# Fused attention and ternary FFN: other PSUM banks and another order of work in the last attention head

## The diff under test

The last head's scores take four banks (3, 5, 7, 4) in turn rather than three; the projection takes one bank (2) rather than two, and so waits for the add of the block before rather than the one before that. The last head's accumulators are banks 0 and 6 in turn rather than 6 and 0, and its first block no longer waits for ScalarE's copy of the head before. All four scores of a block come in a row ahead of the values product. In the last block, `project_last` of rows 10 and 11 and the last values product come ahead of the second half of the projection. On VectorE the last `recip` moves from behind block 0's add to behind block 2's, and the four `normalise_rest` from blocks 4 to 7 to blocks 6 to 9.

```diff
-        pv_last = [bank(6), bank(0)]
-        py = [bank(2), bank(3)]
-        pl = [bank(1)] * (3 * TG) + [bank(4), bank(5), bank(7), bank(6)]
+        pv_last = [bank(0), bank(6)]
+        py = bank(2)
+        pb_last = [bank(3), bank(5), bank(7), bank(4)]
+        pl = [bank(1)] * (3 * TG - 1) + [bank(0), bank(4), bank(5), bank(7), bank(3)]
...
+        REST_AT = 6
...
         def ring_bank(k, i, last):
+            if last:
+                return pb_last[i % len(pb_last)]
             return pb[(TURNS * k + i) % len(pb)]
...
-            eng.wait_ge(s_e, NE * h + i - len(pb) + 1)
+            eng.wait_ge(s_e, NE * h + i - len(pb_last) + 1)
...
-            if k0 == 0:
-                eng.wait_ge(s_o, h + max(0, c - 1))
+            if k0 == 0 and c:
+                eng.wait_ge(s_o, h + c - 1)
...
-                wait(eng, s_yd, n - 1)
+                wait(eng, s_yd, n)
...
-            if m < 3 * TG:
+            if m < 3 * TG - 1:
                 wait(eng, s_ld2, m)
...
             for n in range(NBLK):
-                for j in range(2):
+                for j in range(NCH):
                     last_chunk(eng, NCH * n + j)
                 if n:
                     pv_block(eng, n - 1)
                 else:
                     for x in range(2):
                         pv_half(eng, NH - 2, NBLK - 1, x)
-                for j in range(2, NCH):
-                    last_chunk(eng, NCH * n + j)
-                for j in range(2):
-                    project(eng, n, j)
-                for m in last_at(n):
-                    project_last(eng, m)
-            pv_block(eng, NBLK - 1)
-            for m in last_at(NBLK):
+                project(eng, n, 0)
+                if n == NBLK - 1:
+                    for m in last_at(n) + last_at(NBLK)[:1]:
+                        project_last(eng, m)
+                    pv_block(eng, n)
+                project(eng, n, 1)
+                if n < NBLK - 1:
+                    for m in last_at(n):
+                        project_last(eng, m)
+            for m in last_at(NBLK)[1:]:
                 project_last(eng, m)
...
             for n in range(NBLK):
+                if n == NBLK - 1:
+                    for m in last_at(n) + last_at(NBLK)[:1]:
+                        add_last(m, n)
+                        lasts += 1
                 add_y(n, lasts)
-                if n == 0:
+                if n == 2:
                     recip(2)
-                if NCH <= n < 2 * NCH:
-                    normalise_rest(n - NCH)
-                for m in last_at(n):
-                    add_last(m, n + 1)
-                    lasts += 1
-            for m in last_at(NBLK):
+                if REST_AT <= n < REST_AT + NCH:
+                    normalise_rest(n - REST_AT)
+                if n < NBLK - 1:
+                    for m in last_at(n):
+                        add_last(m, n + 1)
+                        lasts += 1
+            for m in last_at(NBLK)[1:]:
                 add_last(m, NBLK)
```

More of the change, by code:

```diff
@@ L475, in project @@
                 rows = HR if g >= NCH and k else P
-                mm = eng.matmul(py[n % 2][:, j * C:(j + 1) * C], o_parts(g, k)[0:rows, a, t * P:(t + 1) * P],
+                mm = eng.matmul(py[:, j * C:(j + 1) * C], o_parts(g, k)[0:rows, a, t * P:(t + 1) * P],
                                 wop[0:rows, b, k, :], start=(m == 0), stop=(m == len(terms) - 1))
@@ L948, in add_y @@
                 wait(dve, s_ld2, lasts)
-                dve.scalar_tensor_tensor(out=r, in0=py[n % 2].rearrange("p (t c) -> p t c", c=C), scalar=yun[:, 0:1], in1=r,
+                dve.scalar_tensor_tensor(out=r, in0=py.rearrange("p (t c) -> p t c", c=C), scalar=yun[:, 0:1], in1=r,
                                          op0=ALU.mult, op1=ALU.add).then_inc(s_yd, 1)
```

## What the kernel has to compute

```
def attention(x):                       # N, L, C = 2, 2048, 256; H, D = 16, 16
    z = layernorm(x, ln1_g, ln1_b)
    q, _, v = split(z @ w_in.T + b_in, 3)
    k = q
    scores = einsum('nhld,nhsd->nhls', heads(q), heads(k)) / sqrt(D)
    out = einsum('nhls,nhsd->nhld', softmax(scores), heads(v))
    return merge(out) @ w_out.T + b_out

def ffn(x):
    return gelu(x @ ternary(W1).T + b1) @ ternary(W2).T + b2

xn = plain_layernorm(x)
return x + attention(xn) + ffn(xn)
```

## Where the time went without the edit

| what | value |
|---|---|
| median of 3 runs | 1402.43 us |
| the profiled execution, its own time | 1403.4 us |
| its span in the trace | 1401.6 us |
| busy: TensorE, VectorE, ScalarE | 98%, 95%, 88% |
| mean granted TensorE clock | 0.994 |
| last head: first values product of its stretch (line 385) | starts at 1337.74 us |
| VectorE's wait for the sums (line 935), and the start of that reciprocal | 7.6 us, 1348.91 us |
| one late block: scores, values, scores, projection, last row | 0.32, 0.99, 0.32, 1.42, 0.43 us |
| last add of `add_last` on VectorE (line 968), start and length | 1398.99, 0.48 us |

### Its profile

One profiled execution on the slowest core, in us unless ns is written; L12 is line 12 of the kernel. 1 busy time (PEld: TensorE's weight loads), 2 busy tenths in 40 slices (PEclk: granted clock), 3 DMA queues, 4 the chain that ended last, 5 costly groups with the idle time before them and its releaser, 6 DMA issues.

```text
span 1401.6 us, 32162 instructions
## 1 busy us (share of the span) xinstructions
PE 1368.6 (98%) x13350; PEld 468.3 (33%) x13350; DVE 1328.5 (95%) x1396; ACT 1238.4 (88%) x2244; POOL 141.5 (10%) x351
## 2 busy tenths in 40 slices
PE   6999999999999999999999999999999999999999
PEld 4656643222222222222222222222222222222244
DVE  6898999999999999999999999999999999999934
ACT  5564638999999999999999999999999999999965
POOL 2101034000000000000000000000222200002200
PEclk8999999999999999999999999999999999999999
DMA  6012000000010000001000101011121100012122
GB/s 238 27 39 64 31 18 2 32 33 33 33 33 33 32 33 33 33 33 33 33 33 32 33 32 35 29 35 37 57 65 57 50 32 33 32 35 62 40 106 81
DMA packets 33916, 61.75 MB, mean 44 GB/s; under 512 B 11392, under 2 KB 16928, under 8 KB 33514
## 3 DMA queue, kind: packets, MB, share of 16 engines
q1 hardware_dynamic: 33194, 58.04, 12.3%
q10 hardware_dynamic: 576, 1.65, 0.3%
HBM read 41.29 MB, written 16.77 MB: 41 GB/s over the span
## 4 chain that ended last, share of the span: by engine, by line
DVE 70%; PE 23%; DMA 3%; issue 2%; ACT 1%; POOL 0%; SPq 0%; ACTq 0%; DVEq 0%; POOLq 0%
DVE part_max L883 67%; PE ps L385 6%; PE ps L1187 3%; PE ps L399 3%; PE ps L1104 3%; PE ps L358 3%; PE ps L1124 2%; PE ps L476 1%; DMA rows<-in_rows 1%; PE ps L457 1%; ACT w L1081 1%; DMA max_rows<-max_split 1%; DMA w_ternary<-o_recip 0%; PE ps L446 0%; PE ps L486 0%
## 5 line engine op out<-in xcount | busy, mean ns | idle before, releaser
L1081 ACT ACTIVATE w<-ps 128x512 f32<-128x512 f32 x2048 | 1111.2, 595 | 68.8 <-PE ps L446 19.5
L883 DVE TENSOR_REDUCE part_max<-ps 128x1 f32<-128x1024 f32 x1024 | 1161.1, 1212 | 3.9 <-PE ps L358 3.6
L385 PE MATMUL ps<-w,v_ones 128*32 128x256 f32 (+1 forms) x7688 | 627.1, 398 | 0.7 <-DVE resid L804 0.3
L399 PE MATMUL ps<-qry,key 50*128 50x512 f16 x1984 | 398.6, 386 | 8.0 <-ACT w L1081 6.9
L358 PE MATMUL ps<-qry,key 48*128 48x512 f16 x2048 | 393.9, 380 | 4.9 <-DVE part_max L883 4.7
L385 PEld LDWEIGHTS ps<-w,v_ones 128*32 128x32 f32 x7688 | 151.4, 108 | 313.2 <-issue 160.1
L399 PEld LDWEIGHTS ps<-qry,key 50*128 50x128 f16 x1984 | 98.1, 92 | 430.2 <-ACT w L1081 411.4
L358 PEld LDWEIGHTS ps<-qry,key 48*128 48x128 f16 x2048 | 100.0, 93 | 81.8 <-DVE part_max L883 15.7
L675 POOL COPY v_ones<-v_all 128x128 f32<-128x128 f32 x64 | 18.7, 293 | 749.1 <-PE ps L385 749.1
L1048 ACT ACTIVATE q_split<-q_by_factor,sigma_bq 128x512 f16<-128x512 f32 x16 | 11.1, 719 | 63.3 <-DVE q_by_factor L785 62.9
L1187 PE MATMUL ps<-x,w_ternary 128*128 128x512 f16 x256 | 62.1, 381 | 1.6 <-ACT hidden L1052 1.6
(11 more groups left out here) (151 smaller groups left out, 486.9 us busy)
## 6 DMA issues: line engine op xcount, KB each, us to landing
key<-q_parts SPq DMA_DIRECT2D x62, 128.0 KB
qry<-q_parts SPq DMA_DIRECT2D x62, 128.0 KB
o_heads<-o_evacuated SPq DMA_DIRECT2D x31, 256.0 KB, 9.7
key<-q_parts SPq DMA_DIRECT2D x66, 64.0 KB
qry<-q_parts SPq DMA_DIRECT2D x66, 64.0 KB
resid<-in_x SPq DMA_DIRECT2D x8, 512.0 KB, 13.9
q_parts<-q_split SPq DMA_DIRECT2D x16, 256.0 KB, 2.3
out<-resid SPq DMA_DIRECT2D x7, 512.0 KB, 2.9
```

The lines of the kernel that those rows point to most:

```text
L385: mm = eng.matmul(pv[32 * c:32 * c + 2 * D, c0:c1], vst[:, kb, :], prob[kb % 2][:, c * BANK + c0:c * BANK + c1], start=(kb == 0), stop=(kb ...
L399: eng.matmul(ring_bank(v, i, False), key[v][r:r + KROWS, kb * P:(kb + 1) * P], qry[v][r:r + KROWS, c * BANK:(c + 1) * BANK], start=True, s ...
L883: dve.tensor_reduce(part_max[h % 2][:, blk, side:side + 1], pa[a % 2], AX.X, ALU.max).then_inc(s_r, 1)
L1081: act.activation(prob[kb % 2][:, c * BANK:(c + 1) * BANK], ring_bank(k, i, last), ACT.Exp, scale=exp_scale).then_inc(s_e, 1)
```

## Timing with the edit

The kernel needs nearly the same time, 0.28% less.

The changed kernel takes 1398.41 us (median of 20 runs, 1397.28 to 1399.86), the kernel before 1402.44 us (20 runs, 1400.19 to 1403.61). The ratio is 0.9972, with a 95% interval of 0.9966 to 0.9978: 4.0 us, or 0.28%, faster. The profiled execution took 1398.74 us, its span is 1397.0 us.

The account below looks back on a forecast made before the run. TensorE was taken to set the end in the last head, so only its waits, work and tail could win time: 1402.4 - 2.9 - 1.6 - 0.3 + 0.5 = 1398.1 us, range 1396.7 to 1400.3.

Parts of the forecast that it names:

- Three waits: Last head, TensorE: waits of 1.3, 0.9 and 0.7 us would go, together 2.9 us.
- Four scores in a row: Last head's blocks: four scores take 0.54 us for 0.64, 0.1 us in each of 16 blocks, 1.6 us.
- The tail: Last block: half a projection behind the last values product, one last row ahead; last copy starts 0.3 us sooner.
- New waits: Last head, blocks 6 to 9: 0.5 us allowed for waits on bank 1 and for the reciprocal.
- the first wait: Last head's first values product waits 1.3 us for ScalarE's copy out of bank 6; starting in bank 0, nothing.
- block 3's wait: Projection waits 0.9 us for an add behind the last reciprocal; two blocks later the sums have nearly landed.
- the last row's: One last row's projection waits 0.7 us for an add behind a DMA-bound rest tile; two blocks later it is there.
- The strongest way to the other side: Last head: sums 2 us later, single projection bank stalls TensorE; some 4.5 us of new waits, about 1404 us.

## Afterwards

### Why the prediction was right

The prediction was 1398.1 us, as 1402.4 less 2.9 us of waits, 1.6 us of work and 0.3 us of tail, plus 0.5 us of new waits; 1398.41 us was measured. The main cause is that three waits of TensorE in the last head are gone: with the accumulators swapped and VectorE's last reciprocal and rest tiles moved two blocks later, and nothing else, the stretch from the last head's first projection to the last add went from 60.3 us (60.7 in a second profile) to 57.1 us, and the kernel ran at 0.9981 of before (0.9971 to 0.9990). The second cause is four scores in a row: with them put back as two pairs the same stretch of the changed kernel took 56.9 us rather than 55.5.

- **Three waits, 2.9 us by their rows (1.3, 0.9 and 0.7).** All three went. They gave 3.2 us, a little more than the rows say, since a wait also costs at its end: the last row that had waited took 0.67 us of TensorE where the others take 0.43. The blocks with the waits were 1.33, 1.00 and 0.94 us longer than their neighbours (3.06, 3.06 and 3.49 us).
- **Four scores in a row, 0.1 us in each of 16 blocks.** Right as a mechanism: 0.54 us against 0.32 twice. It was worth 1.4 us in the stretch, not 1.6. Block 0's scores lie ahead of the stretch, so 15 blocks count there, and some of it went into waits on bank 1. The Trainium skill, "TensorE: Matmul & The Clock Gate", section "Part 3: Packing small matmuls — row/col tiling", says that matmuls of few rows run concurrently when they are placed on different row groups of the array. The trace agrees: scores of 50 rows are placed at rows 0 and 64 in turn, and a pair takes 0.39 us in the timeline from its start to its modelled end, the mean of a single one (386 ns); a second pair behind it adds 0.22 us.
- **The tail, 0.3 us, as the last values product comes ahead of half a projection.** 0.22 us by the timelines.
- **New waits, 0.5 us allowed for the reciprocal and bank 1.** Bank 1, on which the projection of a last row waits for VectorE's add of the one before, cost 0.17 us in each of two blocks, the reciprocal nothing.
- **What the prediction had wrong: the three waits as terms that don't touch each other.** It gave the first wait (the values product for ScalarE's copy) to the swap of the accumulators and the other two (block 3's projection, and a last row's) to VectorE's new order (the reciprocal and the rest tiles later), with the softmax sums landing when they did before: "two blocks later the sums have nearly landed when VectorE asks for them". With VectorE's order alone that held: its reciprocal waited 0.4 us. In the changed kernel it did not wait at all, for a reason that I had not seen: the store that the sums pass through landed in 2.2 us, not 4.4. In the kernel with the swap alone the store took 2.0 us, and block 3's wait went too, while the last row's grew from 0.7 to 1.2 us; the stretch was 1.8 us shorter, and not only by the 1.3 us of the first wait. So each of the two parts takes block 3's wait away by itself, 1.8 and 1.9 us of those 60.3; together they give 3.2 us and not the sum of 3.7. The sum of the prediction holds for the two together because it counts that wait once.
- **The strongest way to the other side** was a stall of TensorE on the single projection bank. It didn't come, but it is near: with VectorE's last reciprocal and rest tiles put back where they were, the projection of block 2 waited 4.1 us and the kernel took 1404.33 us, slower than before (ratio 1.0014). The prediction's price for such a stall, about 1404 us, was waits alone; here 2.4 us more went because TensorE's granted clock fell from 1.00 to 0.50 (1.2 GHz) in that wait and stayed there until block 3. The move of the reciprocal and the rest tiles is thus worth more in the changed kernel, 5.9 us, than in the kernel before, where by itself it is worth 1.9 us in the trace and 0.8 us in the times.

The timed gain, 4.0 us (3.1 to 4.8 by the interval), is below the 4.3 us that was forecast and at the low side of the traced 4.8 us. The profiled execution of before took 1403.4 us, 1.0 us over the median of its runs, but that isn't in the stretch: the second profile took 1401.82 us, its last head starts 2.0 us earlier, and its stretch is the longer one. So where timed and traced gain part is open, and that the sum came within 0.3 us of the measured time is in part luck: by the trace the three waits were worth 0.3 us more than forecast and the new waits cost 0.2 us less, so by its own terms, as measured, the gain would be 4.8 us; the time shows 4.0.

### What to carry to other kernels

Where an engine shows 98% busy, the page's shares can't say what a reordering is worth; the chain of waits and the lengths of equal blocks beside each other can. Scores of this kind, placed at rows 0 and 64 in turn, are best issued in a row: four took 0.54 us in a row and 0.64 us as two pairs. If the row takes a bank from another ring, look for what the shorter ring now waits for: here it had to be paid for by moving a DMA-bound instruction two blocks later. Look at the granted clock behind a long stall of TensorE: one of 4.1 us cost 6.6 us here, as the clock was at half behind it. Waits that hang on one DMA aren't separate terms: an edit that takes one away can take the next away too, or make it longer.

### What was not expected of the hardware

The store of 256 KB took 4.4, 4.5 and 4.6 us in the three traces (two of them of the kernel before) in which the values product of block 0 waits for ScalarE's copy, and 2.0 to 2.9 us in the five in which it doesn't. All but a few of the store's packets start in its first 2 us in each of them. What differs is when a packet of the instruction queue falls. The DMA view of the kernel before, 1343 to 1344 us, 1 to 2 us after the store was issued (packets, MB, share of 16 engines):

```profile
q1 hardware_dynamic: 112, 0.20, 51.8%
q8 instruction: 1, 0.02, 11.0%
```

One such packet takes 11.0% of 16 engines over 1 us, so about 1.8 us of a single DMA engine. The store is 144 packets; 23 went in the first microsecond, 112 in this one, 1 in the next, and 8 only in the microsecond after that, 1345 to 1346 us:

```profile
q1 hardware_dynamic: 8, 0.01, 5.5%
```

Those nine late packets are one sixteenth of the 144. The instruction packet starts just after 1343.1 us, so it is done at about 1344.9 us, where the first of the nine starts. A second profile of the kernel before has the same picture, with nine late packets too. With only VectorE's reciprocal and rest tiles moved, nine are late again, but the instruction packet starts only at 1343.9 to 1344.0 us, over 0.5 us after the last of the others had started, and takes 1.0 us; what held the nine back until then it doesn't show. With only the accumulators swapped, the instruction packet is gone before the store is issued, in the 3 us ahead of 1340.8 us, and the store's packets have all started 2 us after. With VectorE's order put back in the changed kernel, the packet falls into the store's first microsecond, 6 packets come late and the store takes 2.9 us.

In all eight traces the store takes over 2.2 us when this packet starts between its issue and its landing, and only then; that it is the cause, by standing before the store's share on one DMA engine, is read from the order of the packets, and no run isolates it. Nor is it shown what sets the packet's time. TensorE is 1.3 us further on in its program when it hasn't waited, but that can't be all: from the last head's first projection to the packet it is 1.8 us in the changed kernel and 3.4 us with VectorE's order put back in it, and TensorE has waited in neither. The Trainium skill, "Runtime: NRT & Kernel Launch", section "Instruction fetch mechanics", says that each engine's instructions are fetched in blocks of 16 KiB over a DMA queue that its sequencer drives. The trace agrees in size for this queue, whose 105 packets carried 1.72 MB, 16.4 KB each; those of a second instruction queue were smaller, 41 packets and 0.34 MB, 8.3 KB each.
